# Three rotating banks for B and C, one normalisation per attention tile, gates block by block, and the rank product first in each dense step

## The edit

Four things are altered. In a dense step, the rank product of the chunk before is issued ahead of the new chunk's `L` matmuls and of the rows added for the chunk before that, and no longer behind them. The rows of B and C rotate through banks 4, 5 and 6 (before: B in 4 and 6, C in 5): B of a state is spread in its own step, after the product with C of two states ago, and C after `dBu` of one state ago; y is added one state later. In attention the eight heads' outputs go side by side into bank 7 and are normalised once for the tile, and the scores run two heads ahead. The gates are opened in 512-column blocks: the two x blocks ahead of the scans, the two z blocks within the first scan. The softplus is cut into more steps and the weave's weights are altered to suit.

```diff
-GATES_STEPS, OUT_STEPS, EXPERTS_STEPS = 8, 2, 12
+GATES_STEPS, OUT_STEPS, EXPERTS_STEPS = 10, 2, 12
-DIRECTION_STEPS = NST + 6
+SOFTPLUS_STEPS = 7
+DIRECTION_STEPS = SOFTPLUS_STEPS + NST + 2
...
-            weights = [turn(3), (GATES_STEPS, 34), (DIRECTION_STEPS, 29), turn(0), (DIRECTION_STEPS, 29),
+            halves = [(SOFTPLUS_STEPS, 20), (NST + 2, 29)]
+            weights = [turn(3), (GATES_STEPS, 28), *halves, turn(0), *halves,
...
+                    if 1 <= c <= CHUNKS:
+                        pe.wait_ge(E_in, n)
+                        mm(bank[1 + (c - 1) % 2][:, :], pick[:, CHUNK * (c - 1):CHUNK * c], rank[:, h, :],
+                           start=True, stop=True).then_inc(X_ps, 1)
                     if c >= 2:
                         pe.wait_ge(W_in, n - 1)
                     if c < CHUNKS:
...
                     if c >= 2:
                         add_rows(h, c - 2)
-                    if 1 <= c <= CHUNKS:
-                        pe.wait_ge(E_in, n)
-                        mm(bank[1 + (c - 1) % 2][:, :], pick[:, CHUNK * (c - 1):CHUNK * c], rank[:, h, :],
-                           start=True, stop=True).then_inc(X_ps, 1)
...
                     pe.wait_ge(a_Tsb, g + u + 1)
-                    pe.wait_ge(a_norm, g + u)
                     for j in range(i + 1):
-                        last = mm(bank[7][:, 0:D], probT[:, u % 2, j, :], val[:, par, j, u, :],
+                        last = mm(bank[7][:, D * u:D * u + D], probT[:, u % 2, j, :], val[:, par, j, u, :],
                                   start=(j == 0), stop=(j == i))
...
                 scores(0)
+                scores(1)
                 yield
                 for u in range(HEADS):
-                    if u + 1 < HEADS:
-                        scores(u + 1)
+                    if u + 2 < HEADS:
+                        scores(u + 2)
                     turn_probs(u)
...
                 def spread_B(n):
                     if n >= 2:
-                        pe.wait_ge(dBu_in, n0 + n - 1)
-                    mm(bank[4 + 2 * (n % 2)][:, :], spread3[:, n:n + 1].broadcast_to([P, P]), bc3[:],
+                        pe.wait_ge(hC_in, n0 + n - 1)
+                    mm(bank[4 + 2 * n % 3][:, :], spread3[:, n:n + 1].broadcast_to([P, P]), bc3[:],
                        start=True, stop=True).then_inc(B_ps, 1)
 
                 def spread_C(n):
                     if n >= 1:
-                        pe.wait_ge(hC_in, n0 + n)
-                    mm(bank[5][:, :], spread3[:, NST + n:NST + n + 1].broadcast_to([P, P]), bc3[:],
+                        pe.wait_ge(dBu_in, n0 + n)
+                    mm(bank[4 + (2 * n + 1) % 3][:, :], spread3[:, NST + n:NST + n + 1].broadcast_to([P, P]), bc3[:],
                        start=True, stop=True).then_inc(C_ps, 1)
...
-                pe.wait_ge(act_in, b + 1)
+                pe.wait_ge(act_in, 2 * b + d + 1)
                 mm(bank[6][:, :], wxpT[:, d, :], xz[:, 2 * d, :], start=True, stop=True).then_inc(xd_ps, 1)
...
-                spread_B(0)
-                pe.wait_ge(sp_e, m + 1)
-                yield
                 for n in range(NST):
+                    spread_B(n)
+                    if n == 2:
+                        pe.wait_ge(sp_e, m + 1)
+                    if n >= 2:
+                        add_y(n - 2)
                     spread_C(n)
-                    if n + 1 < NST:
-                        spread_B(n + 1)
-                    if n > 0:
-                        add_y(n - 1)
                     yield
+                add_y(NST - 2)
                 add_y(NST - 1)
...
-                def normalise(u):
-                    dve.wait_ge(a_o, g + u + 1)
-                    dve.reciprocal(rrow[:], psum_row[:, u % 4:u % 4 + 1])
+                def normalise():
+                    dve.wait_ge(a_o, g + HEADS)
+                    by_head = [P, HEADS, D]
+                    seq(lambda: dve.reciprocal(rrow[:], psum_row[:]),
+                        lambda: tt(o_now[:].rearrange("p (a d) -> p a d", d=D),
+                                   bank[7][:, :].rearrange("p (a d) -> p a d", d=D),
+                                   bc(rrow[:], by_head, 2), ALU.mult).then_inc(a_norm, 1))
                     dve.drain()
-                    ts(o_now[:, D * u:D * u + D], bank[7][:, 0:D], rrow[:, 0:1], None, ALU.mult).then_inc(a_norm, 1)
-                    dve.drain()
...
-                dve.wait_ge(sig_e, b + 1)
-                g2 = gate[:, :, :].rearrange("p c s -> p (c s)")
-                seq(lambda: ts(g2, g2, 1.0, None, ALU.add),
-                    lambda: dve.reciprocal(g2, g2))
...
+                open_gate(b, 0)
+                yield
+                through_gate(0).then_inc(act_in, 1)
+                open_gate(b, 2)
+                yield
+                through_gate(2).then_inc(act_in, 1)
...
+            def open_gate(b, c):
+                dve.wait_ge(sig_e, 4 * b + (1, 3, 2, 4)[c])
+                seq(lambda: ts(gate[:, c, :], gate[:, c, :], 1.0, None, ALU.add),
+                    lambda: dve.reciprocal(gate[:, c, :], gate[:, c, :]))
+                dve.drain()
+
+            def through_gate(c):
+                return stt(out=xz[:, c, :], in0=xz[:, c, :], scalar=gsh[:, c:c + 1], in1=gate[:, c, :],
+                           op0=ALU.add, op1=ALU.mult)
...
-                    tt(dBu, dtu[:], bank[4 + 2 * (n % 2)][:, :], ALU.mult).then_inc(dBu_in, 1)
+                    tt(dBu, dtu[:], bank[4 + 2 * n % 3][:, :], ALU.mult).then_inc(dBu_in, 1)
...
-                    tt(hC[:, n % 2, :], hst, bank[5][:, :], ALU.mult).then_inc(hC_in, 1)
+                    tt(hC[:, n % 2, :], hst, bank[4 + (2 * n + 1) % 3][:, :], ALU.mult).then_inc(hC_in, 1)
+                    if d == 0 and n in (4, 8):
+                        open_gate(b, n // 4 * 2 - 1)
+                    if d == 0 and n in (5, 9):
+                        through_gate(n // 4 * 2 - 1)
+                        dve.drain()
```

More of the change, by code:

```diff
@@ L186, in program @@
         negmax = sb("negmax", [P, 2])
-        psum_row = sb("psum_row", [P, 4])
+        psum_row = sb("psum_row", [P, HEADS])
         qz = sb("qz", [P, HEADS, P])
-        rrow = sb("rrow", [P, 1])
+        rrow = sb("rrow", [P, HEADS])
         xzg = sb("xzg", [P, 8, S])
@@ L489, in schedule @@
                   (dense(B - 1, DENSE_STEPS - DENSE_REST, DENSE_STEPS), rest),
-                  (last, [0] * (TPB - 1) * GATHER + [0, 0, 0, 3, 2, 0]))
+                  (last, [0] * (TPB - 1) * GATHER + [0, 0, 0, 2, 2, 0]))
             store(B - 2)
@@ L894, in attend @@
                 yield
-                pe.wait_ge(a_norm, g + HEADS)
+                pe.wait_ge(a_norm, t + 1)
                 for c in range(4):
@@ L957, in direction @@
                 mm(bank[7][:, :], wdtT[:, d, :], dt_low, start=True, stop=True).then_inc(dt_ps, 1)
-                yield
-                yield
+                yield from idle(SOFTPLUS_STEPS - 1)
                 pe.wait_ge(bc_in, m + 1)
-                spread_B(0)
-                pe.wait_ge(sp_e, m + 1)
-                yield
                 for n in range(NST):
+                    spread_B(n)
[3 more added lines that the diff above has]
+                        add_y(n - 2)
                     spread_C(n)
-                    if n + 1 < NST:
-                        spread_B(n + 1)
-                    if n > 0:
-                        add_y(n - 1)
                     yield
+                add_y(NST - 2)
                 add_y(NST - 1)
@@ L1195, in expo @@
                     ac(prob[:, u % 2, 0:w], bank[4 + u % 2][:, 0:w], ACT.Exp, bias=negmax[:, u % 2:u % 2 + 1],
-                       accum_out=psum_row[:, u % 4:u % 4 + 1]).then_inc(a_exp, 1)
+                       accum_out=psum_row[:, u:u + 1]).then_inc(a_exp, 1)
                 act.wait_ge(aq_ps, t + 1)
@@ L1231, in gates @@
                 act.wait_ge(gsh_in, b + 1)
[L1232 to L1235, removed]
+                for c in (0, 2, 1, 3):
+                    ac(gate[:, c, :], xz[:, c, :], ACT.Exp, bias=ngsh[:, c:c + 1], scale=-1.0).then_inc(sig_e, 1)
+                yield from idle(GATES_STEPS - 5)
             def direction(b, d, tiles):
@@ L1255, in direction @@
                 ac(sp_u, sp_w, ACT.Exp, scale=-1.0).then_inc(sp_e, 1)
-                yield from idle(2)
+                yield from idle(SOFTPLUS_STEPS - 2)
                 act.wait_ge(dt_in, m + 1)
@@ L1691, in attend @@
                 for u in range(HEADS):
-                    if u >= 2:
-                        normalise(u - 2)
                     if u + 1 < HEADS:
@@ L1696, in attend @@
                     yield
-                normalise(HEADS - 2)
-                normalise(HEADS - 1)
+                normalise()
                 yield
@@ L1748, in direction @@
                 seq(lambda: ts(sp_w, sp_u, 2.0, None, ALU.add),
-                    lambda: dve.reciprocal(sp_w, sp_w),
-                    lambda: tt(sp_u, sp_u, sp_w, ALU.mult),
```

(10 more changed lines are left out.)

## The program it belongs to

```python
# h: (8, 512, 64), layer-normalised ahead of each block
def product_key_attention(x):                       # 8 heads of 64
    q = (x @ Wq).reshape(b, n, HEADS, DIM) * DIM ** (-0.5)
    kv_scores, ind = product_keys(x)                # 16 rows of 4096 for each head, softmax weights
    k = einsum('bnhk,bnhkd->bnhd', kv_scores, keys_table[ind])
    v = einsum('bnhk,bnhkd->bnhd', kv_scores, values_table[ind])
    attn = softmax(where(causal, einsum('bihd,bjhd->bhij', q, k), neg))
    return einsum('bhij,bjhd->bihd', attn, v).reshape(b, n, HEADS * DIM) @ Wo

def selective_scan(u, dt, A, Bm, C, D):             # 128 channels, 16 states
    for t in time:
        state = state * exp(dt[t] * A) + (dt[t] * u[t]) * Bm[t]
        y[t] = sum_over_states(state * C[t])
    return y + u * D

def bidirectional(x):
    xz = x @ W_in.T
    xz = xz + (mean_over_time(xz) @ W_g.T + b_g)
    x_f, z_f, x_b, z_b = split(xz, 4)
    # each way: xa = silu(x_*); dt, Bm, C from xa; softplus on dt; y = scan(xa, ...) * silu(z_*)
    return concat([y_f, y_b]) @ W_out.T

h = tokens(...); h = h + mix(norm(h)); h = h + product_key_attention(norm(h))
h = h + bidirectional(norm(h)); h = h + experts(norm(h))      # top 2 of 8
```

## Baseline

| what | value |
|---|---|
| time, median of 3 (lowest to highest) | 5019.51 us (5014.78 to 5039.3) |
| profiled execution, its own time | 5019.51 us |
| its span | 5017.7 us |
| TensorE busy | 3728.3 us (74%) |
| VectorE busy | 3247.5 us (65%) |
| GpSimd busy | 3233.8 us (64%) |
| ScalarE busy | 2152.8 us (43%) |
| granted TensorE clock, mean | 0.847 |
| chain that ended last | PE 39%, DVE 33%, POOL 11%, issue 7%, DVEq 5%, ACT 4% |
| GpSimd's gathers (L613) | 3200 of 1004 ns each; idle before them 1464.5 us, 995.3 us of it issue |

### Its profile

One profiled execution on the slowest core, in us unless ns is written; L12 is line 12 of the kernel. 1 busy time (PEld: TensorE's weight loads), 2 busy tenths in 40 slices (PEclk: granted clock), 3 DMA queues, 4 the chain that ended last, 5 costly groups with the idle time before them and its releaser, 6 DMA issues.

```text
span 5017.7 us, 61655 instructions
## 1 busy us (share of the span) xinstructions
PE 3728.3 (74%) x17013; PEld 2297.0 (46%) x17013; DVE 3247.5 (65%) x11285; ACT 2152.8 (43%) x6166; POOL 3233.8 (64%) x3222
## 2 busy tenths in 40 slices
PE   5686778876689667885789668976788688766656
PEld 3333344343455444563456345544456355544522
DVE  4477666558775778569766777577856852364155
ACT  1354444343345434453445334543445354544321
POOL 1377664456677767676777767776767777777700
PEclk9898879887798878897889779987889798977766
DMA  1011111121122212221222112221122122211200
GB/s 24 21 50 51 45 46 39 39 58 49 46 58 69 60 45 54 65 66 43 53 58 71 54 46 57 71 60 45 54 65 66 48 61 71 62 51 51 61 1 1
DMA packets 240286, 255.19 MB, mean 51 GB/s; under 512 B 183521, under 2 KB 184193, under 8 KB 239938
## 3 DMA queue, kind: packets, MB, share of 16 engines
q0 software_dynamic: 102400, 209.92, 15.1%
q1 hardware_dynamic: 129090, 31.86, 2.8%
q10 hardware_dynamic: 8448, 9.44, 0.6%
HBM read 249.93 MB, written 1.05 MB: 50 GB/s over the span
## 4 chain that ended last, share of the span: by engine, by line
PE 39%; DVE 33%; POOL 11%; issue 7%; DVEq 5%; ACT 4%; DMA 0%; POOLq 0%; ACTq 0%
POOL rows L613 11%; PE bank L727 8%; PE bank L798 5%; PE bank L813 4%; DVE mwork L1768 4%; PE bank L677 3%; PE bank L689 3%; DVE weight L1657 3%; DVE mwork L1774 2%; DVE look L1605 2%; DVE xzg L1723 2%; PE bank L872 2%; ACT rows L1100 2%; PE bank L947 2%; DVEq L1766 1%
## 5 line engine op out<-in xcount | busy, mean ns | idle before, releaser
L613 POOL DMA_INDIRECT rows<-in_kv_table,ids_now x3200 | 3213.5, 1004 | 1464.5 <-issue 995.3
L1100 ACT ACTIVATE rows<-rows,w_ring 128x128 f32<-128x128 f32 x3200 | 1002.1, 393 | 93.6 <-DMA rows<-in_kv_table,ids_now 91.3
L727 PE MATMUL bank<-rows,idf 128*128 128x128 f32 x5632 | 756.5, 298 | 99.6 <-DVE rows L1471 87.4
L727 PEld LDWEIGHTS bank<-rows,idf 128*128 128x128 f32 x5632 | 745.3, 214 | 175.9 <-DVE rows L1471 107.3
L1657 DVE SCALAR_TENSOR_TENSOR weight<-bank,weight 128x512 f32<-128x512 f32 x448 | 309.7, 691 | 630.2 <-PE bank L820 619.9
L798 PE MATMUL bank<-weight,tab 128*128 128x512 f32 x896 | 513.8, 658 | 7.6 <-DVE weight L1657 7.6
L1151 ACT ACTIVATE weight<-bank 128x512 f32<-128x512 f32 x448 | 265.1, 592 | 523.4 <-PE bank L798 512.8
L813 PE MATMUL bank<-part,pick 128*128 128x512 bf16 x1344 | 411.6, 420 | 71.8 <-DVE weight L1657 69.9
L1107 ACT ACTIVATE k_now<-bank 128x64 f32<-128x64 f32 x200 | 44.5, 222 | 856.3 <-PE bank L727 856.3
L942 PE MATMUL bank<-bc,spread 128*128 128x512 bf16 x256 | 114.0, 445 | 374.0 <-DVE mwork L1774 369.3
L1244 ACT ACTIVATE mwork<-dt,negA 128x512 f32<-128x512 f32 x256 | 183.3, 717 | 370.8 <-DVE mwork L1768 210.3
(11 more groups left out here) (303 smaller groups left out, 6106.6 us busy)
## 6 DMA issues: line engine op xcount, KB each, us to landing
rows<-in_kv_table,ids_now POOLq DMA_INDIRECT x3200
tab<-in_kv_table SPq DMA_DIRECT2D x448, 64.0 KB
mwork<-in_W_gT ACTq DMA_DIRECT2D x8, 1024.0 KB, 5.6
out<-h ACTq DMA_DIRECT2D x8, 128.0 KB, 2.0
xzg<-in_ids_by_feature SPq DMA_DIRECT2D x1, 512.0 KB, 3.6
eW<-in_L_ffn_W SPq DMA_DIRECT2D x2, 256.0 KB
wqpk<-in_L_ffn_Wq_pk SPq DMA_DIRECT2D x2, 128.0 KB
wq<-in_L_ffn_Wq SPq DMA_DIRECT2D x2, 128.0 KB
```

What stands on the lines that cost most here:

```text
L613: pool.indirect_dma_start(rows[:, slot, k, :], None, A["kv_table"], bass.IndirectOffsetOnAxis(ap=ids_now[:, parity, c:c + 1], axis=0),).th ...
L727: last = mm(bank[0][:, 0:2 * D], idf[:], rows[:, slot_of(b, j, hd), k, :], start=(k == 0), stop=(k == n - 1))
L1100: last = ac(rows[:, slot, k, :], rows[:, slot, k, :], ACT.Copy, scale=w_ring[:, t % RING, c:c + 1])
```

## Measured

Run time went down by 3.6%.

The changed kernel takes 4842.01 us (median of 4 runs, 4840.09 to 4847.8) against 5020.93 us for the kernel before beside it; the ratio is 0.964, 95% interval 0.9613 to 0.9666, or 181 us of 5021. The profiled execution has a span of 4846.0 us.

The account below looks back on a forecast made before the run. The prediction held that no single engine bounds a batch, with hand-overs between engines; rank product 15, third bank 5 and normalisation 5 us sum to 25 us a batch, 150 us over six, giving 4870 us, 8 times in 10 between 4765 and 4985.

Parts of the forecast that it names:

- No single engine bounds a batch: Whole batch: TensorE busy 468.7 and VectorE 423.1 of 605 us; the change acts on hand-overs and removes hardly any work.
- A batch taken as 605 us: Whole batch: the forecast took its length as 605 us and priced the waits in it, such as 84.3 us, per batch.
- The rank product first: Dense step: up to 62 us of VectorE's 84.3 us wait a batch could go; a quarter counted, 15 us a batch.
- The third bank: Scan: takes most of TensorE's 50.0 us wait for the product with C; VectorE limits there, so a tenth, 5 us a batch.
- One normalisation: Attention: removes TensorE's 22.9 us wait for VectorE between heads; TensorE nearly full there, so a quarter, 5 us a batch.
- The gates by block: Gates: opening them by block moves VectorE's work and removes none; nothing counted in the batches.
- 25 us a batch for six batches: Whole kernel: the terms' sum per batch, taken over six batches, 150 us saved.
- Slower, if VectorE waits for B ahead of `dBu`: Scan: late B costs 1.5 us in half of 256 states, dense gain lost, about 5210 us; chance of slower 0.07.
- The gathers leave room: GpSimd: gathers of 1004 ns plus about 311 ns issue, 24 units of 16, take about 505 us, leaving room for the gain.

Follow-up runs that it names:

- run 81: Not a run's label: the words say that in the whole run VectorE was busy 81 us less, kernel before against changed kernel (3247.5 to 3166.5).

## Review

### Why the prediction was right in its total, and which terms were off

The main cause of the 181 us (ratio 0.964, 0.9613 to 0.9666) is two of the four parts: the rank product at the head of the dense step and the single normalisation of an attention tile. Taken back out of the changed kernel one at a time they cost 58 us and 64 us (ratios 0.9756, 0.9734 to 0.9778, and 0.9768, 0.9746 to 0.9789); the three banks cost 16 us, which the intervals don't tell from nothing (0.9671, 0.965 to 0.9691), and the gates, softplus steps and pacing none (0.9643, 0.9622 to 0.9665). These costs add up to 138 us; the other 43 us belong to no part by itself. The forecast of 4870 us, range 4765 to 4985, held the measured 4842 us. That it came so near is in part luck: one term was half of what it measured, one twice, batch 0 was left out, and a batch was taken too long.

- **No single engine bounds a batch; hand-overs lie between, and the change takes away hardly any work.** The first half held: what went is mostly idle time. A stretch of 605 us shrank to 582 with TensorE busy 468.7 and then 464.7 us. The second half did not hold for VectorE: in batches 1 to 5 it was busy 1959.4 us before and 1907.9 behind the change, in the whole run 81 us less (3247.5 to 3166.5), and nearly all of that is the normalisation.

- **A batch taken as 605 us.** That stretch was more than a batch: it holds 433 of GpSimd's gathers, a batch has 384 and takes 545 us (2724 us for five). The waits priced for a batch were too large by this (a batch measured apart, 1620 to 2166 us, had 66.7 us of waiting for the rank product and not 84.3), and the room that the gathers leave, with their own 505 us, was 40 us a batch and not 100.

- **The rank product first: a quarter of what can be saved, 90 us in all.** Right in size, between its two measures: 109 us when it alone was added to the kernel before, 58 us when it alone was taken out of the changed one. Alone it cut VectorE's idle time ahead of the selection that needs the product by 268 us (630.2 to 362.3), and 112 us of that came back as waiting for the scores of attention (239.9 to 351.7), as the forecast said that a part would. In the changed kernel the idle time ahead of the selection is 585.6 us, almost what it was; with the product put back it is 741.5 us, so the product still saves 156 us there. What fills the place is another part: with the scores one head ahead and not two, it is 380.6 us, and the wait for the scores 417.0 and not 203.2 us, for 5 us of time. A wait that doesn't shrink was no sign that the part gave nothing.

- **The third bank: it takes most of TensorE's wait in the scan, of which a tenth counts, 30 us in all.** Small, as said: 16 us, not resolved. "Most of the wait" did not hold: with the old banks and order TensorE waited 418.3 us for VectorE in the scan, with three banks still 291.3. That the wait costs little fits its place, stretches where VectorE is the limit (43.6 of 50 us busy in one of them).

- **One normalisation: a quarter of a wait of 22.9 us a batch, 30 us in all.** This is the term that was mis-sized: it measured 64 us together with the scores two ahead. With the scores alone put back to one ahead the kernel took 4855.05 us (ratio 0.965, 0.9629 to 0.967), 5 us more, and with the normalisation of each head put back as well a further 59 us. The sum priced the wait on TensorE's side and left out what it took of VectorE. For each head a reciprocal and a product stood in VectorE's line ahead of the next head's row maximum; one head in the kernel before (start us, us, what):

```profile
3112.00 0.15 DVE L1683 RECIPROCAL rrow<-psum_row 128x1 f32<-128x1 f32 x1
3112.23 0.28 DVE L1685 TENSOR_SCALAR o_now<-bank,rrow 128x64 f32<-128x64 f32 x1
3112.61 0.42 DVE L1678 TENSOR_REDUCE negmax<-bank 128x1 f32<-128x256 f32 x1
```

  That is 0.61 us for each of 256 heads, 156 us of VectorE's line; the groups' busy time fell from 72.7 + 40.8 to 22.1 + 6.5 us. Before, and behind the change:

```profile
L1685 DVE TENSOR_SCALAR o_now<-bank,rrow 128x64 f32<-128x64 f32 x256 | 72.7, 284 | 20.9 <-issue 1.3
L1683 DVE RECIPROCAL rrow<-psum_row 128x1 f32<-128x1 f32 x256 | 40.8, 159 | 140.5 <-PE bank L872 137.1
```

```profile
L1685 DVE TENSOR_TENSOR o_now<-bank,rrow 128x512 f32<-128x512 f32 x32 | 22.1, 692 | 2.4
L1684 DVE RECIPROCAL rrow<-psum_row 128x8 f32<-128x8 f32 x32 | 6.5, 203 | 80.1 <-PE bank L873 79.9
```

  That is 85 us of busy time less. How the 59 us divide between VectorE's shorter line and the wait that left TensorE was not tried. The Trainium skill, VectorE: DVE Perf Modes, section on the TRN2 errata, says that each instruction with its source in SBUF pays a fixed extra, so that one large tile is better than many small ones; the trace agrees: the reciprocal, which reads SBUF, took 159 ns for one column and 203 ns for eight. The product, which reads a PSUM bank, goes the same way: 64 columns took 284 ns and 512, as another operation, 692 ns, where eight small ones cost 2272 ns.

- **The gates by block: nothing in the batches.** It held: 4848.29 us with the gates, the softplus steps and the weights as before, against 4842.01. Eight reciprocals of 2048 columns took 12953 ns each, thirty-two of 512 columns 3353 ns each, so the work is nearly the same (103.6 and 107.3 us). The Trainium skill, Perfetto Trace Analysis, section Optimizing Scalar/DVE Operations, says that breaking up instructions may let work be done sooner where an unsaturated engine makes others wait; TensorE did wait 15.9 us for the gates in a batch before, but no gain shows in this run.

- **25 us a batch for six batches.** The mean was near, the count lucky. Five batches gained 131 us (2724 to 2593), 26 us each, batch 0, which the sum left out, 44 us, and the last two gave nothing (979 and 986 us). Those two were at the pace of GpSimd's gathers already: gathers and issue filled 961 of their 979 us.

- **Slower, if VectorE waits for B ahead of `dBu`.** It did not happen: that wait was 12.8 + 6.2 = 19 us in the whole run of the changed kernel, and none before.

- **The gathers leave room.** True, though 40 us a batch and not 100. In the five batches GpSimd waited 215.6 us for folded rows before and 81.8 us behind the change; gathers and their issue filled 2521 of 2724 us and now fill 2516 of 2593. That the parts share this room fits two measurements: the batches that had none gained nothing, and the rank product gives 109 us when it comes first and 58 us when it comes last. That the gathers are what the parts run into, and not some other wait, is argued from these; no run made the gathers faster.

### What to carry to other kernels

Where engines with fixed orders pass work to each other, look at what stands in line ahead of the one instruction that the other engine waits for, and move or merge that; here one matmul moved ahead of five others and the merging of the small instructions of eight heads gave most of 181 us, and a further buffer for an engine that was not the limit gave almost nothing. Price a merge on both sides: the wait that it takes from one engine and the line that it shortens on the other. A wait can move from one line to another at no gain in time, so judge a part by a run without it and not by one wait. Find the engine whose work the change leaves as it is (here GpSimd with its gathers) first, since its idle time is the most that all the parts together can gain.

### What was not expected of the hardware

Nothing of the chip itself was a surprise. Of the trace: matmul records that it lacks (118 of 448 rank products behind the change) turn the waits for them into waits for an unknown releaser, 327.0 us here (8.2 us with the product put back to its old place, where 432 of the 448 are in the trace), which have to be counted with the others before a wait is said to have fallen.
